# The mask of the third layer's attention scores: added on VectorE between PSUM and SBUF, in place of a TensorE matmul of identity and mask

## Chip, cores and metric

The kernel runs on 8 cores of one Trainium2 chip, in two dies of four (cores 0 to 3 and 4 to 7). The cores share the batch and nothing else: each takes 16 of the 128 samples, and they don't talk to one another. The time is that of the slowest core on the device, in microseconds (us).

## What is computed

Four graph layers stand one on top of another, each of the form `x = x + L(relu(layernorm(x)))`. x has 128 samples of 128 nodes with 256 features; adj (128 x 128) holds the edges and is the same for all samples. The change is in the third layer (`L2_gnn` in the reference), which is attention with 4 heads of 64, with the scores of node pairs without an edge masked out:

```python
def _L2_gnn_ref(x, adj, wq, bq, wk, bk, wv, bv, wo, bo):
    q = (x @ wq.T + bq).reshape(b, n, H, HD).transpose(0, 2, 1, 3)
    k = (x @ wk.T + bk)...                   # the same, and v
    scores = jnp.einsum('bhnd,bhmd->bhnm', q, k) / jnp.sqrt(jnp.float32(HD))
    scores = jnp.where(adj[None, None] == 0, -jnp.inf, scores)
    attn = jnp.nan_to_num(jax.nn.softmax(scores, axis=-1), nan=0.0)
    out = jnp.einsum('bhnm,bhmd->bhnd', attn, v)
    ...
    return out @ wo.T + bo
```

The layers around it are: a two-stage graph attention with an MLP (`L0`, the dearest in matmuls), a graph attention with 4 heads (`L1`), and a bilinear one (`L3`). All of them have a masked softmax too.

## The kernel before, in words

**Units and stages.** A core's 16 samples are 8 units of 2 samples (G = 2, T = 256 columns). A unit goes through three stages in the code: A is the first layer, B holds the second and third (`l` = 1 and 2 in `bx`, `bp`, `b_exp`, `b_total`, `b_norm`), C the fourth. Every matmul of weights is done three times with operands split in a high and a low part (`three`, L397 to L399), which is most of TensorE's time.

**Order.** There are no loops over the work on an engine. Each engine has one list, written out by hand, such as `s_l2(4); m2(6, 0); m2(6, 1); h1(7, 0); h2(6); ...`, and runs it strictly in order; the eight units are interleaved in it, with stages A, B and C of different units in flight together. Semaphores tie the engines: `full` says that a job's PSUM bank is written, `taken` that it has been read out and may be claimed again. `BANK_JOBS` says which job uses which of the 8 banks, and after which other.

**The third layer's scores of one unit.** TensorE (`s_l2`, L600) claims two banks, one for each side i. A side holds the heads that lie in partitions 0 to 63 or 64 to 127 of query and key, for both samples: 4 blocks of 128 columns, 512 in all. It first puts the mask into each bank with one bfloat16 matmul of identity and `mask_ne` (L607), then adds the scores with 4 small groups per side (L612). The scores are negated (the query is scaled by `-QK_SCALE`), so a masked place gets +9e15 and the softmax takes a minimum. Then, per side g:

1. VectorE, `b_max2` (L1130): the minimum of each of the 4 blocks, read from PSUM.
2. ScalarE, `b_exp` (L827): four exponentials of 128 columns, one per block, from PSUM to the tile `bz`, with the minimum as bias. The last one releases the bank.
3. VectorE, `b_total` (L1134, L1135, L1139): sum, reciprocal, and a factor of 0 for rows without an edge.
4. GpSimd, `b_norm` (L1283): `bz` times the reciprocal.
5. TensorE, `bp` (L408): four transposes of `bz`; ScalarE, `b_pt` (L835), copies them to `bpt`; TensorE, `v_l2` (L625), multiplies by the values.

`bz` is the same tile that the second layer (l = 1) uses before; there VectorE's `b_lrelu` writes it (L1123), waits for its own `taken`, and takes the minimum from SBUF (L1126).

**Other steps that the text speaks of.** `elu_f` (L1064) and `out1_lo` (L1069) finish stage A's first half, and `m2` on TensorE waits for them. `m2` and `m2_hi` on ScalarE (L786, L791) and `m2_lo` on VectorE (L1074) prepare the input of `h2` (TensorE, the weights `hand_w`). `f_split` (L1108), `rows_2` (L1113), `rows_3` (L1119) and ScalarE's `rows_l1` (L808, L810) build the rows of the second layer's scores. The parts of the lists in which the scores stand are

```python
# VectorE
... total(4, 0); elu_u(3, 2); elu_f(3, 2); b_max2(1, 0); b_max2(1, 1); b_lrelu(2, 0); y0(3); b_lrelu(2, 1)
b_total(1, 2, 0); b_total(1, 2, 1); ...
... elu_u(6, 1); elu_f(6, 1); b_max2(4, 0); out1_lo(6, 1); b_max2(4, 1); b_lrelu(5, 0); b_lrelu(5, 1)
m2_lo(6); b_total(4, 2, 0); b_total(4, 2, 1); ...
# ScalarE
... b_exp(4, 2, 0); b_exp(4, 2, 1); m2(6); m2_hi(6)
```

Of the kernel before, what the change touches and what calls it, by code (L numbers as in the profile page):

```python
# [43 lines left out]
def gnn_stack_kernel(nc, ins, out):  # L44
# [22 lines left out]
    with ctx:  # L67
# [253 lines left out]
        with nc.Block() as block:  # L321
# [57 lines left out]
            def _(pe):  # L379
# [220 lines left out]
                def s_l2(u):  # L600
# [4 lines left out]
                    pe.wait_ge(*taken("2k", u))  # L605
                    for psum in sides:
                        nc.tensor.matmul(four(psum[:, :]), ident_bf[:, :], mask_ne[:, :].unsqueeze(1).to_broadcast([P, FC * G, N]), start=True, stop=False)  # L607
                    for c in range(FC):
                        for g in range(G):
                            for i, psum in enumerate(sides):  # L610
                                r = slice(i * HD, (i + 1) * HD)
                                last = nc.tensor.matmul(psum[:, (c * G + g) * N:(c * G + g + 1) * N], b_query(u)[r, c, g * N:(g + 1) * N],  # L612
                                                        b_keys(u)[r, c, g * N:(g + 1) * N], start=False, stop=(c, g) == (FC - 1, G - 1))
                                if (c, g) == (FC - 1, G - 1):
                                    last.then_inc(J["2s"].full, 1)
# [89 lines left out]
            def _(act):  # L705
# [116 lines left out]
                def b_exp(u, l, g):  # L822

                    act.wait_ge(S["b_z_max"], at(u, 2 * G, (l - 1) * G + g))
                    src = bz[bs(u)][:, g, :] if l == 1 else bank("2s", u, g)[:, :]
                    for h in range(HEADS):
                        last = nc.scalar.activation(bz[bs(u)][:, g, h * N:(h + 1) * N], src[:, h * N:(h + 1) * N], ACT.Exp,  # L827
                                                    bias=b_max[bs(u)][:, g, h:h + 1], scale=-1.0)
                    last.then_inc(S["b_exp"] if l == 1 else J["2s"].taken, 1)

# [97 lines left out]
            def _(dve):  # L928
# [199 lines left out]
                def b_max2(u, i):  # L1128
                    dve.wait_ge(*full("2s", u, i))
                    nc.vector.tensor_reduce(b_max[bs(u)][:, i, :], four(bank("2s", u, i)[:, :]), AX, ALU.min).then_inc(S["b_z_max"], 1)  # L1130

                def b_total(u, l, g):
                    dve.wait_ge(*((S["b_exp"], at(u, G, g)) if l == 1 else taken("2s", u, g)))
                    link(nc.vector.tensor_reduce(b_sum[bs(u)][:, g, :], four(bz[bs(u)][:, g, :]), AX, ALU.add))  # L1134
# [236 lines left out]
```

## Time and profile before

| | |
|---|---|
| time, three runs | 407.68, 409.34, 411.98 us (median 409.34) |
| the profiled execution | span 407.1 us on its slowest core, core 2; the cores have 399.7 to 407.1 |
| its own time | not listed apart; the median of the runs is 2.2 us over its span |
| TensorE busy | 363.8 us (89%), 2704 matmuls |
| weight loads | 327.4 us (80%) |
| VectorE busy | 298.5 us (73%), 721 instructions |
| ScalarE busy | 265.3 us (65%), 612 instructions |
| GpSimd busy | 113.4 us (28%), 153 instructions |

The span runs from the first to the last instruction on one core. A busy share is an average over the whole span: the first 60 us belong to loads and weights, the last 60 to the last units, and between them the eight units overlap. Matmuls are pipelined and their ends are modelled, so a busy TensorE may still be waiting for a few tenths of a microsecond here and there. A list runs in order, so one late input holds back all that stands behind it.

### The profile page before, as it was taken

To read this page: it belongs to the slowest core of one execution; us is meant where nothing else is said; L and a number is where in the kernel's file an instruction comes from. 1 tells how busy PE (TensorE), PEld (TensorE's weight loads), DVE (VectorE), ACT (ScalarE), POOL (GpSimd) and SP (SyncE) were. 2 spreads that over 40 slices of the span, in tenths; PEclk is the share of its full clock that TensorE was granted. 3 is DMA by queue.
4 is the path that set the end of the run, shared out by engine and by line. 5 is a ranking of instruction groups with operands and counts; after the bars stand their busy time and mean duration, and the time that the engine had idled before them with its cause. 6 is when DMAs were issued, how large, how long until landed. Compare 5 with 4: busy or idle time off the path is not lost.

```text
span 407.1 us, 7398 instructions; the slowest of 8 cores (399.7 to 407.1 us)
## 1 busy us (share of the span) xinstructions
PE 363.8 (89%) x2704; PEld 327.4 (80%) x2704; DVE 298.5 (73%) x721; ACT 265.3 (65%) x612; POOL 113.4 (28%) x153
## 2 busy tenths in 40 slices
PE   4996999897889999999997999999999898588774
PEld 4995898785888999899897889988889697477562
DVE  5347746958976996999769977889699977763442
ACT  2375556678678958884896498678768845743431
POOL 1003001423221450334323433411352433340320
PEclk9787899999999999999999999999999999998897
DMA  6975110000000000000000000000000000000001
GB/s 139 284 136 199 27 52 2 0 2 0 2 2 1 2 0 2 0 3 26 2 2 1 2 26 2 1 28 2 0 2 2 26 2 2 1 27 0 26 2 52
DMA packets 12114, 11.03 MB, mean 27 GB/s; under 512 B 2992, under 2 KB 10800, under 8 KB 12080
## 3 DMA queue, kind: packets, MB, share of 16 engines
q1 hardware_dynamic: 12080, 10.57, 9.5%
q8 instruction: 22, 0.36, 0.4%
q14 instruction: 12, 0.10, 0.1%
HBM read 8.47 MB, written 2.10 MB: 26 GB/s over the span
## 4 chain that ended last, share of the span: by engine, by line
PE 54%; DVE 23%; ACT 7%; SPq 4%; issue 4%; POOL 4%; DMA 3%; POOLq 0%; DVEq 0%
PE bank L397 11%; PE bank L398 10%; PE bank L399 10%; PE bank L408 6%; DMA x<-in_x 3%; PE bank L590 2%; PE bank L422 2%; PE bank L501 2%; PE bank L423 2%; PE bank L625 2%; DVE b_sum L1134 2%; DVE b_st L1003 1%; DVE o L1056 1%; POOL b_rs L1259 1%; SPq L332 1%
## 5 line engine op out<-in xcount | busy, mean ns | idle before, releaser
L1283 POOL TENSOR_TENSOR bz_even<-bz_even,b_inv 128x512 f32<-128x512 f32 x16 | 17.5, 1098 | 47.3 <-DVE b_inv L1139 33.1
L1272 POOL TENSOR_TENSOR az<-az,a_inv 128x256 f32<-128x256 f32 x16 | 10.8, 674 | 55.3 <-DVE a_inv L1049 55.2
L397 PE MATMUL bank<-fc_w_hi,a_mid_hi 128*128 128x512 f32 x64 | 25.8, 404 | 0.0
L399 PE MATMUL bank<-fc_w_hi,a_mid_lo 128*128 128x512 f32 x64 | 25.0, 391 | 0.0
L398 PE MATMUL bank<-fc_w_lo,a_mid_hi 128*128 128x512 f32 x64 | 25.0, 390 | 0.0
L726 ACT ACTIVATE o<-bank,mlp_b 128x256 f32<-128x256 f32 x32 | 13.4, 470 | 13.5 <-PE bank L399 13.5
L397 PE MATMUL bank<-a_in_hi,mlp_w_hi 128*128 128x256 f32 x64 | 19.4, 302 | 1.5 <-DVE a_in_lo L1030 1.5
L1257 POOL TENSOR_TENSOR b_ve<-b_mv,eps_t 128x2 f32<-128x2 f32 x16 | 4.0, 251 | 56.3 <-DVE b_mv L1007 56.3
L397 PE MATMUL bank<-a_mid_hi,mlp_w_hi 128*128 128x256 f32 x64 | 18.7, 292 | 0.2 <-DVE a_mid_lo L1069 0.2
L399 PE MATMUL bank<-a_in_hi,mlp_w_lo 128*128 128x256 f32 x64 | 18.6, 291 | 0.0
L398 PE MATMUL bank<-a_in_lo,mlp_w_hi 128*128 128x256 f32 x64 | 18.6, 291 | 0.0
L1283 POOL TENSOR_TENSOR bz_odd<-bz_odd,b_inv 128x512 f32<-128x512 f32 x12 | 12.4, 1040 | 21.1 <-DVE b_inv L1139 18.0
L1036 DVE TENSOR_TENSOR a_mid_lo<-o,a_mid_hi 128x512 fp32r<-128x512 f32 x16 | 11.0, 695 | 9.7 <-ACT a_mid_hi L731 9.7
L398 PE MATMUL bank<-a_mid_lo,mlp_w_hi 128*128 128x256 f32 x64 | 18.1, 283 | 0.0
L399 PE MATMUL bank<-a_mid_hi,mlp_w_lo 128*128 128x256 f32 x64 | 18.1, 283 | 0.0
L501 PE MATMUL bank<-apt,ah 128*128 128x128 f32 x128 | 17.4, 289 | 0.0
L501 PEld LDWEIGHTS bank<-apt,ah 128*128 128x128 f32 x128 | 16.7, 207 | 0.1
L1056 DVE SCALAR_TENSOR_TENSOR o<-bank,o 128x512 f32<-128x512 f32 x24 | 16.3, 680 | 0.0
L775 ACT ACTIVATE a_in_hi_float<-a_in_hi_float 128x512 f32<-128x512 f32 x16 | 10.1, 632 | 7.8 <-DVE a_in_hi_float L1055 7.6
L745 ACT ACTIVATE ah<-bank 128x512 f32<-128x512 f32 x16 | 9.5, 596 | 8.2 <-PE bank L399 8.0
L408 PE MATMUL bank<-ident,bz_even 128*128 128x128 f32 x64 | 9.6, 277 | 5.7 <-POOL bz_even L1283 5.6
L397 PEld LDWEIGHTS bank<-a_in_hi,mlp_w_hi 128*128 128x128 f32 x64 | 12.8, 200 | 1.7 <-issue 1.7
(438 smaller groups left out, 1433.3 us busy)
## 6 DMA issues: line engine op xcount, KB each, us to landing
x<-in_x SPq DMA_DIRECT2D x8, 256.0 KB, 4.9
out<-x SPq DMA_DIRECT2D x8, 256.0 KB, 2.1
bz_even<-in_w_mlp SPq DMA_DIRECT2D x1, 512.0 KB, 6.2
bz_odd<-in_w_fcT SPq DMA_DIRECT2D x1, 512.0 KB, 8.7
bt_even<-in_w_fcT SPq DMA_DIRECT2D x1, 512.0 KB, 10.1
bpt_even<-in_w_fc SPq DMA_DIRECT2D x1, 512.0 KB, 9.8
bpt_odd<-in_w_fc SPq DMA_DIRECT2D x1, 512.0 KB, 10.5
bt_odd<-in_w_mlp SPq DMA_DIRECT2D x1, 512.0 KB, 9.3
```

The costliest lines, as they stand in the source:

```text
L397: nc.tensor.matmul(psum, lhs[0], rhs[0], start=start, stop=False)
L398: nc.tensor.matmul(psum, lhs[0], rhs[1], start=False, stop=False)
L399: return nc.tensor.matmul(psum, lhs[1], rhs[0], start=False, stop=stop)
L408: last = nc.tensor.transpose(psum[:, i * P:(i + 1) * P], s, ident[:, :])
L501: last = nc.tensor.matmul(psum[:, i * T + g * N:i * T + (g + 1) * N], ah[u % A_UNITS][:, g, c * P:(c + 1) * P], apt[u % A_UNITS][:, g * N: ...
L726: last = nc.scalar.activation(o1[u % A_UNITS][:, m, :], bank("m1", u, j)[:, i * T:(i + 1) * T], ACT.Relu, bias=mlp1_b[:, m:m + 1])
L745: nc.scalar.activation(ah[u % A_UNITS][:, g, :], bank("h1", u, g)[:, :], ACT.Copy).then_inc(J["h1"].taken, 1)
L775: nc.scalar.activation(aE(u, k % 2), aE(u, k % 2), ACT.Exp).then_inc(S["a_e2"], 1)
L1036: nc.vector.tensor_tensor(a_mid[1][u % A_UNITS][:, r, :], o1[u % A_UNITS][:, r, :], a_mid[0][u % A_UNITS][:, r, :], ALU.subtract).then_inc ...
L1056: nc.vector.scalar_tensor_tensor(out=aR(u, k % 2), in0=bank(name, u, j)[:, :], scalar=0.0, in1=aR(u, k % 2), op0=ALU.max, op1=ALU.add).the ...
L1272: nc.gpsimd.tensor_tensor(z, z, spread(a_inv[u % A_UNITS][:, :]), ALU.mult).then_inc(S["a_norm"], 1)
L1283: nc.gpsimd.tensor_tensor(z, z, spread(b_inv[bs(u)][:, g, :]), ALU.mult).then_inc(S["b_norm"], 1)
```

## The change

TensorE no longer puts the mask into the banks; the first score matmul of each block starts the accumulation anew. VectorE adds the mask on the way from PSUM to `bz`, releases the bank with that, waits for its own result and takes the minimum from `bz`. ScalarE's exponentials now work in place on `bz`, in both layers alike, and signal `b_exp` in both. For the first side of unit 0 VectorE also waits until the masks are made. The lists and the assignment of banks stay as they are.

```diff
                     pe.wait_ge(*taken("2k", u))
-                    for psum in sides:
-                        nc.tensor.matmul(four(psum[:, :]), ident_bf[:, :], mask_ne[:, :].unsqueeze(1).to_broadcast([P, FC * G, N]), start=True, stop=False)
...
-                                                        b_keys(u)[r, c, g * N:(g + 1) * N], start=False, stop=(c, g) == (FC - 1, G - 1))
+                                                        b_keys(u)[r, c, g * N:(g + 1) * N], start=True, stop=True)
...
                 def b_exp(u, l, g):
-                    src = bz[bs(u)][:, g, :] if l == 1 else bank("2s", u, g)[:, :]
+                    z = bz[bs(u)][:, g, :]
                     for h in range(HEADS):
-                        last = nc.scalar.activation(bz[bs(u)][:, g, h * N:(h + 1) * N], src[:, h * N:(h + 1) * N], ACT.Exp,
+                        last = nc.scalar.activation(z[:, h * N:(h + 1) * N], z[:, h * N:(h + 1) * N], ACT.Exp,
                                                     bias=b_max[bs(u)][:, g, h:h + 1], scale=-1.0)
-                    last.then_inc(S["b_exp"] if l == 1 else J["2s"].taken, 1)
+                    last.then_inc(S["b_exp"], 1)
...
                 def b_max2(u, i):
                     dve.wait_ge(*full("2s", u, i))
-                    nc.vector.tensor_reduce(b_max[bs(u)][:, i, :], four(bank("2s", u, i)[:, :]), AX, ALU.min).then_inc(S["b_z_max"], 1)
+                    if (u, i) == (0, 0):
+                        dve.wait_ge(consts_ready, 2)
+                    z = four(bz[bs(u)][:, i, :])
+                    nc.vector.tensor_tensor(z, four(bank("2s", u, i)[:, :]), mask_ne[:, :].unsqueeze(1).to_broadcast([P, FC * G, N]), ALU.add) \
+                        .then_inc(J["2s"].taken, 1)
+                    dve.wait_ge(*taken("2s", u, i))
+                    nc.vector.tensor_reduce(b_max[bs(u)][:, i, :], z, AX, ALU.min).then_inc(S["b_z_max"], 1)
 
                 def b_total(u, l, g):
-                    dve.wait_ge(*((S["b_exp"], at(u, G, g)) if l == 1 else taken("2s", u, g)))
+                    dve.wait_ge(S["b_exp"], at(u, 2 * G, (l - 1) * G + g))
```

## Rows read from the trace of the kernel before

**Rows 1.** Cores: span from first to last instruction, mean granted TensorE clock.

```profile
core 2: 407.1 us, clock 0.964
```

**Rows 2.** The page: busy time by engine, and the chain that ended last.

```profile
PE 363.8 (89%) x2704; PEld 327.4 (80%) x2704; DVE 298.5 (73%) x721; ACT 265.3 (65%) x612; POOL 113.4 (28%) x153
...
PE 54%; DVE 23%; ACT 7%; SPq 4%; issue 4%; POOL 4%; DMA 3%; POOLq 0%; DVEq 0%
```

**Rows 3.** Windows of 20 us: length, busy PE, PEld, DVE, ACT, POOL, clock, DMA.

```profile
300.00:320.00 20.00, 19.51 (x161) 17.91 (x160) 18.90 (x44) 16.25 (x39) 5.61 (x8) 1.00 0.00 1
```

**Rows 4.** The chain in order of time (start, length), at unit 0's scores.

```profile
125.27 0.43 PE bank L607 x2
```

**Rows 5.** The chain at unit 1's scores.

```profile
165.61 1.20 DVE b_max L1130 x2
...
167.44 0.69 DVE b_max L1126
...
172.33 1.04 POOL bz_odd L1283
```

**Rows 6.** Groups by line and shape: busy us, mean ns of one | idle before.

```profile
L1064 DVE SCALAR_TENSOR_TENSOR ah<-a_in_hi_float,o 128x512 f32<-128x512 f32 x8 | 6.1, 760 | 0.5
...
L1130 DVE TENSOR_REDUCE b_max<-bank 128x4 f32<-128x512 f32 x16 | 10.4, 683 | 4.1 <-PE bank L612 4.1
...
L827 ACT ACTIVATE bz_even<-bz_even,b_max 128x128 f32<-128x128 f32 x32 | 10.1, 406 | 0.4 <-DVE b_max L1126 0.4
...
L827 ACT ACTIVATE bz_even<-bank,b_max 128x128 f32<-128x128 f32 x32 | 9.0, 371 | 1.6 <-DVE b_max L1130 1.5
...
L1055 DVE TENSOR_SCALAR a_in_hi_float<-a_in_hi_float 128x512 f32<-128x512 f32 x16 | 8.1, 503 | 4.9 <-ACT a_in_hi_float L771 4.9
...
L1123 DVE SCALAR_TENSOR_TENSOR bz_even<-bank,bt_even 128x512 f32<-128x512 f32 x8 | 5.5, 683 | 1.5 <-ACT bt_even L820 1.5
```

**Rows 7.** Timeline (start, length, [idle before]) after unit 0's scores.

```profile
135.37 2.04 POOL L1283 TENSOR_TENSOR bz_odd<-bz_odd,b_inv 128x512 f32<-128x512 f32 x2
...
137.23 0.60 PE L408 MATMUL bank<-ident,bz_odd 128*128 128x128 f32 x4
```

**Rows 8.** Timeline of VectorE at unit 2's scores.

```profile
196.57 0.69 DVE L1130 TENSOR_REDUCE b_max<-bank 128x4 f32<-128x512 f32 x1 [0.17 <-PE bank L612]
197.61 0.41 DVE L1119 TENSOR_SCALAR b_in_hi_lo_odd<-b_in_hi_lo_odd,head_s,head 128x256 fp32r<-128x256 f32 x1 [0.35 <-ACT b_in_hi_lo_odd L810]
```

**Rows 9.** Timeline of GpSimd and TensorE after unit 2's scores.

```profile
200.37 2.18 POOL L1283 TENSOR_TENSOR bz_even<-bz_even,b_inv 128x512 f32<-128x512 f32 x2 [7.72 <-DVE b_inv L1139]
...
202.12 0.66 PE L408 MATMUL bank<-ident,bz_even 128*128 128x128 f32 x4
```

**Rows 10.** Timeline of three engines around unit 4's scores.

```profile
277.04 0.69 DVE L1069 TENSOR_TENSOR a_mid_lo<-o,a_mid_hi 128x512 fp32r<-128x512 f32 x1
...
278.37 1.14 ACT L827 ACTIVATE bz_even<-bank,b_max 128x128 f32<-128x128 f32 x4 [0.25 <-DVE b_max L1130]
...
280.40 0.63 ACT L791 ACTIVATE a_in_hi<-o 128x512 fp32r<-128x512 f32 x1
...
281.06 0.69 DVE L1074 TENSOR_TENSOR a_in_lo<-o,a_in_hi 128x512 fp32r<-128x512 f32 x1
...
282.08 0.28 PE L397 MATMUL bank<-hand_w_hi,a_in_hi 128*128 128x256 f32 x1
```

**Rows 11.** The chain at unit 5's scores.

```profile
312.64 1.02 ACT bz_odd L827 x4
...
316.58 1.09 DVE a_in_lo L1074
```

**Rows 12.** Timeline of VectorE after unit 6's scores.

```profile
345.15 0.48 DVE L1108 SCALAR_TENSOR_TENSOR b_in_hi_lo_last<-bank,neg_lo,bf_last 128x256 fp32r<-128x256 f32 x1 [0.90 <-PE bank L399]
```

**Rows 13.** Timeline of VectorE and GpSimd at unit 7's scores.

```profile
374.98 1.29 DVE L1130 TENSOR_REDUCE b_max<-bank 128x4 f32<-128x512 f32 x2 [0.84 <-PE bank L612]
...
378.12 2.18 POOL L1283 TENSOR_TENSOR bz_last<-bz_last,b_inv 128x512 f32<-128x512 f32 x2 [9.63 <-DVE b_inv L1139]
```

## Prediction

> **What bounds the kernel now.** I read the cores first, then the busy shares and the chain, then each unit's scores. Core 2 is the slowest, its span is 407.1 us [rows 1]. The median of the three runs is 409.34 us, so 2.2 us lie outside the span. I make the sum against the span of 407.1 and add the 2.2 at the end. By busy shares TensorE is first with 89%, VectorE has 73%, ScalarE 65% [rows 2]. That suggests that work should leave TensorE. The chain that ended last says less: TensorE holds 54% of it and VectorE 23% [rows 2]. The queues are written out by hand and run in order, so TensorE is full in most stretches only because everything arrives in time, and where it does not, the chain goes through VectorE. In the stretch from 300 to 320 us VectorE is busy 18.90 of 20 us [rows 3]. There an added instruction has almost no idle time to go into. So the question is where, unit by unit, the added VectorE work meets the chain.
>
> **The prices.** TensorE loses two matmuls of identity and mask per unit. On the chain the pair takes 0.43 us [rows 4]; over 8 units that is 3.4 us less TensorE work. On VectorE each side (two per unit, 16 in all) becomes a pair: an addition from PSUM to SBUF, a wait for its own result, and the reduction. The kernel already has that very pair in the first layer of attention: two reductions from PSUM in a row, begun at 165.61, take 1.20, which is 0.60 each; then L1123 begins at 166.81 and its reduction L1126 runs from 167.44 for 0.69, to 168.13, so the pair takes 1.32 [rows 5]. A side therefore costs 1.32 - 0.60 = 0.72 us more, a unit 1.44 us, all units 11.5 us. The trace has no addition with a bfloat16 mask that is repeated four times. Its nearest rows are 683 ns (L1123, one operand from PSUM, one from SBUF), below it 503 ns (L1055, one operand) and above it 760 ns (L1064, two operands from SBUF) [rows 6]. I take 683 because operands and shape are the nearest; the ends are 0.18 less and 0.08 more per addition. The reduction moves from PSUM, where one lasts 683 ns [rows 6], to SBUF, where L1126 lasts 0.69 us [rows 5], so nothing. ScalarE's exponentials now read SBUF: 406 instead of 371 ns [rows 6], four per side, so 0.14 us per side, 0.28 per unit.
>
> On the reduction the Trainium skill differs from the row. "Perfetto Trace Analysis", section "Optimizing Scalar/DVE Operations", gives VectorE an access overhead of about 60 ns on SBUF and 125 on PSUM, so each reduction would get some 65 ns shorter. With the 9 or so reductions that lie on the path below, the estimate by that page would be 0.6 us lower. The rows show no such difference, so I don't use it.
>
> The banks of the scores are released after the addition and no longer after the exponentials, so earlier. I give that nothing, since no wait on these banks is on the chain. The new wait for the mask in unit 0 costs nothing: it was made long before the first scores at 125 us [rows 4].
>
> **Unit by unit.** The gain counts where TensorE's own queue is the chain before the scores; the loss counts as far as the delay on VectorE exceeds the time by which its consumer was early. I follow each delay to the next TensorE instruction that waits for it.
>
> Unit 0. The mask pair is on the chain [rows 4], so TensorE is 0.43 early. Nine VectorE steps later the total of unit 1's first layer comes about 1.0 late (part of the 1.44 goes into VectorE's idle time before the first reduction). GpSimd's pair of normalisations that ran from 135.37 for 2.04 us ended its first one at 136.4, and the transposes that read it began at 137.23 [rows 7], 0.8 later, of which I take 0.1 for the hand-over. 1.0 against 0.7: TensorE stalls, and goes on about 0.3 us later than before, its 0.43 spent.
>
> Unit 1. Both reductions are on the chain themselves, and the chain stays on VectorE until GpSimd's normalisation at 172.33 [rows 5]. TensorE's gain before it is in no one's way. The whole 1.44 us arrives: +1.4.
>
> Unit 2. TensorE is again early by 0.43. Of the 1.44 about 0.7 goes into idle time: VectorE had waited 0.35 ahead of L1119 between the two reductions, and the first reduction itself waited 0.17 for the scores [rows 8]. The normalisations that began at 200.37, two in 2.18 us, then end the first 0.7 later, at 202.1, and its transposes (202.12 [rows 9]) come at about the old time: +0.1.
>
> Unit 3. Before its scores TensorE waits for VectorE anyway, so no gain. Its probabilities are not needed for many microseconds, and its neighbours (m2_lo of unit 5, rows_3 of unit 4) were early by about as much as they are delayed, by my reading of the timeline there to 0.2 us: +0.1, the least supported of the eight terms.
>
> Unit 4. The queue of VectorE has elu_f, b_max2(4, 0), out1_lo (L1069 at 277.04), b_max2(4, 1) [rows 10]. TensorE waits for L1069; that moves by 0.5. Then the second exponentials, at 278.37, must wait for the second maximum. It comes at 279.6, so they end at 280.9, and behind them in ScalarE's queue stands m2_hi (L791 at 280.40), which moves by 1.3, with it m2_lo (L1074 at 281.06), for which TensorE's hand-layer matmuls wait. They began at 282.08 [rows 10], 0.3 after it was done; with 0.1 to 0.2 of that for the hand-over the slack is 0.1 to 0.2: +1.2, which takes in the 0.5.
>
> Unit 5. The chain runs through the first four exponentials at 312.64, and then through b_total, v_bias and m2_lo (L1074 at 316.58 [rows 11]). The first maximum comes 0.72 later, the exponentials take 0.14 more; the second maximum and rows_3 push the first b_total back by 1.1 us. All of it reaches m2_lo: +1.1.
>
> Unit 6. TensorE is 0.43 early. VectorE had waited 0.90 us ahead of L1108 [rows 12], which takes in most of the 1.44. The rest delays ScalarE's rows of unit 7 a little: +0.3.
>
> Unit 7. TensorE is 0.43 early and the reductions start at once, at 374.98 for 1.29 us [rows 13]. From there all is a chain: the first maximum 0.72 later, the first exponentials 0.14, the second maximum 1.44 and its exponentials 0.14. The second total starts when they end, at 378.55, its reduction, reciprocal and mask of empty rows take 1.25, and the second of the normalisations that began at 378.12 (two in 2.18 us [rows 13], so the second at 379.2) begins at 379.8: +0.6.
>
> Sum: 0.3 + 1.4 + 0.1 + 0.1 + 1.2 + 1.1 + 0.3 + 0.6 = 5.1 us. 407.1 + 5.1 = 412.2, with 2.2 outside the span **414.4 us**, 1.2% slower. Some ten additions lie on that path, so the ends of their price give 1.8 less and 0.8 more. The idle times that I set against the delays may be off by some 0.2 in each of six units. The forecast's own range is 411.5 to 416.5.
>
> **The rivals.** (A) Everything on VectorE is hidden, because TensorE is the busiest engine: 8 times 0.43 is a gain, 409.34 - 3.4 = 405.9 us. For it speaks 89% against 73% [rows 2]; against it, the chain of unit 1, which holds both reductions [rows 5]. The Trainium skill points this way: "Perfetto Trace Analysis", section "Identifying the Most-Contended Engine", says that the engine with the highest occupancy is the one to relieve first. By the rows that engine is TensorE, and the stretches say otherwise. 8 in 100.
>
> (B) The slack takes in all but unit 1. The old chain loses the mask pair in units 0, 2, 6 and 7 (4 times 0.43 = 1.7) and gains 1.4: 409.0 us, no change. For it speaks that only unit 1's reductions are on the chain by name. It decides if ScalarE's queue in units 4 and 5 can take the later maximum, that is, if m2_hi moves by less than 0.2 us. 25 in 100.
>
> (C) The delays add up in every unit, since VectorE has no idle time to give: 8 times (1.44 + 0.28) less 3.4 is 10.4, so 419.7 us. VectorE's 18.90 of 20 us speaks for it [rows 3], its idle 0.90 in unit 6 against it [rows 12]. 15 in 100.
>
> **How the numbers follow.** The forecast has 52 in 100. A measurement of this kernel tells a change from none at about 1%, 4.1 us, so slower begins at 413.4. Of the forecast's range some two thirds lie above it: 0.35, with (C) 0.15, gives 0.50. The other third (0.17), (B) and half of (A) lie within 1%: 0.46. The half of (A) beyond it is 0.04. The range of 8 in 10 takes in (B) and most of the way to (C), since there the six idle times are all too large: 408 to 419.
>
> **What would show it.** Right: L607 gone, 16 additions of about 0.68 us at the place of b_max2, exponentials at 0.40 instead of 0.37; VectorE's busy time up by 11 us and TensorE's down by 3 to 5; a stall of TensorE ahead of the transposes of bz in unit 1, of over 1 us where it was under 0.2; m2_lo of units 6 and 7 (L1074) later by over 1 us after the scores. Wrong: an addition well over or under 0.68 us; the delay of unit 4 taken in ahead of m2_hi; or a granted clock that falls in the middle after a stall, which the trace of before shows at 1.00 on this core in the stretch of rows 3, and for which I have put in nothing.

## The result, and the profile after

The changed kernel takes 415.46 us (median of 4 runs, 414.89 to 416.96), the kernel before took 408.52 beside it (4 runs): ratio 1.0187, 95% interval 1.0154 to 1.0221. It is slower: by 6.9 us at the medians, by 6.3 to 9.0 by the interval, where 5.1 were forecast. Ratios, here and below, are of undisturbed executions alone, without those in which a whole die of four cores was slowed.

The slowest core of the profiled execution, its busy shares and its chain (they answer to [rows 1, 2]):

```profile
core 3: 413.8 us, clock 0.963
...
PE 363.9 (88%) x2688; PEld 327.1 (79%) x2688; DVE 310.4 (75%) x737; ACT 268.3 (65%) x612; POOL 113.4 (27%) x153
...
PE 43%; DVE 30%; ACT 10%; issue 5%; SPq 4%; POOL 4%; DMA 3%; POOLq 0%; DVEq 0%
```

VectorE has 12 us more work: the 16 additions (10.9 us), and 0.9 us by which two of its other instructions became longer, as the section on units 6 and 7 shows. The chain has moved from TensorE (54% to 43%) to VectorE (23% to 30%) and ScalarE (7% to 10%). TensorE's busy time has not fallen (363.8 to 363.9) although 16 matmuls of 0.4 us are gone. The likely reason, not shown by a run of its own, is that more of the others ran at the lower clock: the median core has a mean granted clock of 0.970 before and 0.962 after.

The groups by line and shape (busy us, mean ns of one | idle before), as in [rows 6]:

```profile
L825 ACT ACTIVATE bz_even<-bz_even,b_max 128x128 f32<-128x128 f32 x64 | 20.3, 390 | 4.3 <-DVE b_max L1134 3.9 <-DVE b_max L1124 0.4
...
L1134 DVE TENSOR_REDUCE b_max<-bz_even 128x4 f32<-128x512 f32 x8 | 5.5, 686 | 0.3
...
L1131 DVE TENSOR_TENSOR bz_even<-bank,mask_ne 128x512 f32<-128x512 f32 x8 | 5.5, 682 | 2.4 <-PE bank L610 2.4
```

The addition lasts 682 ns (683 forecast), the reduction 686 from SBUF as against 683 from PSUM, the exponential 390 (four in a row 1.28 us, as against 1.14 [rows 10], so 0.14 more per side, as forecast). A side takes 1.32 us from the addition's start to the next instruction, as the chain shows. In order of time (start, length):

```profile
125.40 0.68 DVE bz_even L1131
126.11 0.69 DVE b_max L1134
...
165.84 0.69 DVE b_max L1134
167.16 0.69 DVE b_max L1134
...
199.69 0.70 DVE b_max L1134
...
236.10 0.69 DVE b_max L1134
...
278.86 0.69 DVE b_max L1134
...
315.48 0.69 DVE b_max L1134
...
347.39 0.70 DVE b_max L1134
...
352.55 1.19 DVE b_in_hi_lo_last L1117
...
380.68 0.69 DVE b_max L1134
```

A minimum of every unit now stands in the chain; of the units whose rows were read before, unit 1 had its minima there and unit 0 the mask matmuls [rows 4, 5].

Where TensorE stands waiting for it (its timeline, core 3: start, length, [idle before <- releaser]), one line each for units 1, 2, 3, twice for 4 and 5, twice for 6, and 7:

```profile
173.42 0.63 PE L408 MATMUL bank<-ident,bz_odd 128*128 128x128 f32 x4 [0.84 <-POOL bz_odd L1287]
...
202.73 0.27 PE L533 MATMUL bank<-mask_gt,ident_bf 128*128 128x256 bf16 x1 [0.72 <-ACT apt L739]
...
231.77 0.36 PE L422 MATMUL bank<-a_mid_hi,fa_w 128*128 128x256 f32 x1 [0.64 <-DVE a_mid_lo L1034]
...
280.20 0.39 PE L397 MATMUL bank<-a_mid_hi,mlp_w_hi 128*128 128x256 f32 x1 [1.20 <-DVE a_mid_lo L1067]
...
285.04 0.36 PE L397 MATMUL bank<-hand_w_hi,a_in_hi 128*128 128x256 f32 x1 [0.40 <-DVE a_in_lo L1072]
...
320.14 0.63 PE L408 MATMUL bank<-ident,bz_odd 128*128 128x128 f32 x4 [0.88 <-POOL bz_odd L1287]
...
321.83 0.35 PE L422 MATMUL bank<-a_in_hi,fa_w 128*128 128x256 f32 x1 [0.85 <-DVE a_in_lo L1072]
...
352.57 1.09 PE L408 MATMUL bank<-ident,bz_even 128*128 128x128 f32 x4 [3.73 <-POOL bz_even L1287]
...
353.87 0.59 PE L575 MATMUL bank<-mask_gt,ident_bf 128*128 128x512 bf16 x1 [0.21 <-DVE b_in_hi_lo_last L1117]
...
386.45 1.09 PE L408 MATMUL bank<-ident,bz_last 128*128 128x128 f32 x4 [0.68 <-POOL bz_last L1287]
```

The same waits of units 3, 4 (the first) and 6 in the kernel before (core 2):

```profile
230.31 0.36 PE L422 MATMUL bank<-a_mid_hi,fa_w 128*128 128x256 f32 x1 [0.19 <-DVE a_mid_lo L1036]
...
277.79 0.39 PE L397 MATMUL bank<-a_mid_hi,mlp_w_hi 128*128 128x256 f32 x1 [0.22 <-DVE a_mid_lo L1069]
...
348.42 0.63 PE L408 MATMUL bank<-ident,bz_even 128*128 128x128 f32 x4 [3.17 <-POOL bz_even L1283]
```

**The measure used below.** A core's start differs from run to run by some microseconds with its loads of x. So each event is timed from VectorE's v_bias of unit 0, just ahead of the first third-layer scores, and the shift of a kernel is its median over the eight cores less that of the kernel before. Up to unit 4 the cores agree within 0.1 us, but for those on which the clock fell: one core or none in most kernels, three to five in e1_both, i1_interleaved and w2_before_warm. Behind unit 5 they spread more (by 3.6 us at v_l2 of unit 6 in the kernel before), so a shift of the end may be off by half a microsecond. "Share of unit u" is what the shift grows by from the message product (v_l2) of unit u-1 to that of unit u:

| unit | forecast | shift at its v_l2 | share |
|---|---|---|---|
| 0 | 0.3 | +0.38, +0.60 at its residual | 0.6 |
| 1 | 1.4 | +2.05 | 1.45 |
| 2 | 0.1 | +2.50 | 0.45 |
| 3 | 0.1 | +2.93 | 0.4 |
| 4 | 1.2 | +4.08 | 1.15 |
| 5 | 1.1 | +5.07 | 1.0 |
| 6 | 0.3 | +6.61 | 1.5 |
| 7 | 0.6 | +7.72 | 1.1 |
| end | 5.1 | +7.54 | |

In units 0 to 6 the scores start 0.44 us earlier than the unit before left them (+2.05 to +1.61, +2.50 to +2.04, and so on): that is the removed pair of matmuls [rows 4], and it is lost again within the unit. In unit 7, behind the stretch with the low clock, the gain does not show (+6.61 to +6.58).

### The profile page after: what moved, and what is told of

Same layout as the page of the kernel before. It is cut to its first block, busy times and chain, and to the rows that moved or that the text cites. A ratio compares the mean times of both kernels' runs of the same rounds, so it can differ in the third digit from the quotient of the medians.

```text
span 413.8 us, 7383 instructions; the slowest of 8 cores (407.4 to 413.8 us)
## 1 busy us (share of the span) xinstructions
PE 363.9 (88%) x2688; PEld 327.1 (79%) x2688; DVE 310.4 (75%) x737; ACT 268.3 (65%) x612; POOL 113.4 (27%) x153
## 4 chain that ended last, share of the span: by engine, by line
PE 43%; DVE 30%; ACT 10%; issue 5%; SPq 4%; POOL 4%; DMA 3%; POOLq 0%; DVEq 0%
PE bank L397 8%; PE bank L399 8%; PE bank L398 8%; PE bank L408 5%; DMA x<-in_x 3%; PE bank L590 2%; ACT bz_even L825 2%; DVE b_max L1134 2%; DVE b_sum L1138 2%; PE bank L623 2%; DVE o L1054 2%; SPq L332 2%; PE bank L422 1%; DVE b_st L1001 1%; DVE a_in_hi_float L1053 1%
## 5 line engine op out<-in xcount | busy, mean ns | idle before, releaser
L825 ACT ACTIVATE bz_even<-bz_even,b_max 128x128 f32<-128x128 f32 x64 | 20.3, 390 | 4.3 <-DVE b_max L1134 3.9
L825 ACT ACTIVATE bz_odd<-bz_odd,b_max 128x128 f32<-128x128 f32 x48 | 15.1, 390 | 2.9 <-DVE b_max L1134 2.6
L408 PE MATMUL bank<-ident,bz_even 128*128 128x128 f32 x64 | 10.5, 296 | 6.3 <-POOL bz_even L1287 6.2
```

The costliest lines, as they stand in the source:

```text
L408: last = nc.tensor.transpose(psum[:, i * P:(i + 1) * P], s, ident[:, :])
L825: last = nc.scalar.activation(z[:, h * N:(h + 1) * N], z[:, h * N:(h + 1) * N], ACT.Exp, bias=b_max[bs(u)][:, g, h:h + 1], scale=-1.0)
```

## Experiments

### The two halves alone

e1_both puts the mask matmuls back and keeps the addition (the mask is added twice); e2_neither is the kernel before without any mask.

```
e1_both, s_l2 of the changed kernel:
+  for psum in sides:
+      nc.tensor.matmul(four(psum[:, :]), ident_bf[:, :], mask_ne..., start=True, stop=False)
   (and the scores with start=False again)
e2_neither, s_l2 of the kernel before: the same two lines removed, start=True, stop=True
```

> The changed kernel with the two mask matmuls of each unit put back, so that the mask is added twice, by TensorE and by VectorE (what is masked gets twice the offset; the rest of the computation is unchanged). It measures what taking the matmuls away brought, while VectorE's addition stays. My theory (the work lies on a chain that changes engines): the 0.43 us count only in units 0, 2, 6 and 7, where TensorE is the chain before the scores, so this is about 1.3 to 1.7 us slower than the changed kernel, some 417 us. Rival A (TensorE is the bound): 8 times 0.43 = 3.4 us slower than the changed kernel, 419 us. If the gain was hidden altogether: no difference.

> The kernel before without the two mask matmuls of each unit and with nothing in their place: the third layer's mask is left out of the computation. It is the removal alone. My theory: the chain holds the pair in units 0, 2, 6 and 7, so 1.7 us less than the kernel before at most, and somewhat less where VectorE is just behind, 1.0 to 1.7 us. Rival A: 3.4 us less. In the trace each unit's scores end 0.43 us earlier, and in units 1, 3, 4 and 5 the step after them keeps its old time.

Measured: e1_both 1.0176 (1.0112 to 1.0241), e2_neither 0.9941 (0.9905 to 0.9976). By the traces the end shifts by +9.13 us with both, +7.54 with the change, -1.36 with neither. So by the traces taking the matmuls off TensorE brings 1.4 to 1.6 us, not the 3.4 that they take there, and the addition alone costs 9.1. The timed runs bear out only the removal from the kernel before (2.4 us of 409.41, by its interval 1.0 to 3.9); e1_both cannot be told from the changed kernel by its ratio. Up to v_l2 of unit 5, where the clock has little part yet, the removal is worth 0.7 (e1_both) and 0.8 us (e2_neither). In e2_neither the gain of 0.44 appears at the scores of units 0 to 6 but stays only in units 0, 2 and 6. The matmul that was removed, from e1_both (group by line: busy us, mean ns of one):

```profile
L607 PE MATMUL bank<-mask_ne,ident_bf 128*128 128x512 bf16 x16 | 4.8, 384 | 0.0
```

### Unit 4: which queue holds the second layer's low half

Three reorderings of the changed kernel, each at unit 4:

```
e3_act_order, ScalarE:
- b_exp(4, 2, 0); b_exp(4, 2, 1); m2(6); m2_hi(6)
+ b_exp(4, 2, 0); m2(6); m2_hi(6); b_exp(4, 2, 1)
e6_unit4_lists, that, and on VectorE:
- b_lrelu(5, 0); b_lrelu(5, 1); m2_lo(6)
+ b_lrelu(5, 0); m2_lo(6); b_lrelu(5, 1)
e8_out1_first, VectorE alone:
- b_max2(4, 0); out1_lo(6, 1); b_max2(4, 1)
+ out1_lo(6, 1); b_max2(4, 0); b_max2(4, 1)
```

> The changed kernel with one step moved in ScalarE's list: the second exponentials of unit 4 stand behind m2(6) and m2_hi(6) in place of ahead of them. It tests the mechanism that I gave for unit 4: the later second maximum holds back m2_hi and with it m2_lo(6), for which TensorE waits. My theory: m2_lo(6) comes 0.6 to 1.3 us earlier than in the changed kernel, unit 4's share of the loss falls from 1.2 to about 0.5 us (what is left is out1_lo behind the first addition), and all that follows comes 0.7 us earlier: some 0.7 us less. Rival: VectorE's own queue holds m2_lo(6) (its additions and the second layer's pairs stand ahead of it), then it moves by under 0.3 us and the time stays.

> The changed kernel with both lists reordered around unit 4: on ScalarE the high half of the second layer's messages of unit 6 ahead of the second exponentials of unit 4 (as in the run with ScalarE's order alone), and on VectorE the low half ahead of the leaky relu of unit 5's second side. Theory (what the run with ScalarE's order alone left standing): VectorE's own queue held the low half, by the two additions of 0.68 us and the work behind them. Then the low half comes 0.6 us or more earlier than in the changed kernel, by the 0.68 us that one leaky relu takes, and unit 4 adds 0.5 to 0.7 us in place of 1.15; the end moves by -0.3 to -0.6 us (ratio 1.017 to 1.018). Rival: the low half is needed no sooner by TensorE than the rows behind it, which the leaky relu now delays: the low half comes earlier and unit 4 still adds 1.0 us or more.

> The changed kernel with one move in VectorE's list at unit 4: the low half of the second layer's first output of unit 6 goes ahead of the addition and minimum of the first side, in place of between the two sides. In the changed kernel TensorE's second-layer product of unit 6 waits 1.2 us for it (0.2 in the kernel before), and that is the first and larger part of what unit 4 costs. Theory: the product starts 0.9 to 1.0 us earlier against unit 4's score start; but VectorE then stands idle for the 0.7 us until ScalarE has written the high half, both sides' exponentials come 0.7 us later, and the next low half with them, so that unit 4's whole share stays at 1.0 to 1.8 us: the addition is paid in either order, since the list has no free 0.7 us there. Rival: with the product early, the rest catches up and unit 4's share falls to 0.5 us or less.

Measured: 1.0183 (1.0100 to 1.0265), 1.0155 (1.0097 to 1.0213), 1.0175 (1.0119 to 1.0232); the changed kernel's 1.0187 lies in all three intervals, so the traces have to tell. TensorE's waits in unit 4, e3_act_order first:

```profile
277.95 0.39 PE L397 MATMUL bank<-a_mid_hi,mlp_w_hi 128*128 128x256 f32 x1 [1.20 <-DVE a_mid_lo L1067]
...
282.60 0.35 PE L397 MATMUL bank<-hand_w_hi,a_in_hi 128*128 128x256 f32 x1 [0.21 <-DVE a_in_lo L1072]
```

In e6_unit4_lists:

```profile
280.66 0.39 PE L397 MATMUL bank<-a_mid_hi,mlp_w_hi 128*128 128x256 f32 x1 [1.20 <-DVE a_mid_lo L1067]
...
290.43 0.63 PE L408 MATMUL bank<-ident,bz_odd 128*128 128x128 f32 x4 [0.66 <-POOL bz_odd L1287]
```

In e8_out1_first, VectorE's step and TensorE's two waits:

```profile
277.61 0.69 DVE L1067 TENSOR_TENSOR a_mid_lo<-o,a_mid_hi 128x512 fp32r<-128x512 f32 x1 [0.70 <-ACT a_mid_hi L777]
...
278.36 0.38 PE L397 MATMUL bank<-a_mid_hi,mlp_w_hi 128*128 128x256 f32 x1 [0.67 <-DVE a_mid_lo L1067]
...
284.51 0.36 PE L397 MATMUL bank<-hand_w_hi,a_in_hi 128*128 128x256 f32 x1 [1.72 <-DVE a_in_lo L1072]
```

With ScalarE's order changed, m2_lo(6) comes only 0.19 us earlier, and unit 4's share is 0.95 us in place of 1.15. ScalarE's queue was the last to hold it, but by those 0.19 us alone: VectorE's own list stands right behind. With both lists changed m2_lo(6) comes 0.7 us earlier and TensorE no longer waits for it at all, but then waits 0.66 us for unit 5's probabilities, whose leaky relu now stands behind it, and unit 4's share is 1.4 us in place of 1.15. With out1_lo(6, 1) in front, TensorE's first wait falls from 1.20 to 0.67 us, VectorE stands idle for 0.70, and the second wait grows from 0.40 to 1.72: share 1.9 us. (The product came 0.6 us earlier, not the 0.9 to 1.0 expected, since in that order it waits for ScalarE's high half.) So in unit 4 the two additions are paid as time in VectorE's own queue. Whichever step stands behind them, its consumer on TensorE waits. No order of VectorE's list tried here had a free place for them.

### Addition next to its own reduction, or apart

i1_interleaved:

```
- add 0; min 0; add 1; min 1
+ add 0; add 1; min 0; min 1        (in all units)
```

> The changed kernel with each side's minimum taken out of the addition's step and put behind both additions: addition 0, addition 1, minimum 0, minimum 1 in place of addition 0, minimum 0, addition 1, minimum 1. The bytes and the instructions are the same; only no instruction follows directly on the one whose result it reads. Theory: the minimum right behind its own addition starts late because it waits for that addition's end to be seen (each side costs VectorE the addition's 0.68 us and some 0.7 us for the minimum); with another instruction between, VectorE is done with both sides 0.1 to 0.3 us earlier in each unit, the end moves by -0.3 to -1 us (ratio 1.015 to 1.018). Rival 1: VectorE's instructions follow each other without such a pause, and the pair takes the same time to 0.05 us: the ratio stays at 1.018 to 1.020. Rival 2: the first side's exponentials now come 0.7 us later and ScalarE, not VectorE's end, is what the unit waits for: the end moves by +1 us or more (over 1.021).

Measured: 1.0239 (1.0164 to 1.0314). That is above the changed kernel's 1.0187, though the intervals overlap; by the traces the end shifts by +10.69 us in place of +7.54. Both the theory and a form of rival 2 show, in different units. Up to unit 1 the pair is 0.26 us shorter per unit (shift at v_l2 of unit 0 +0.12 in place of +0.38, of unit 1 +1.53 in place of +2.05). An instruction that waits for the one before it on VectorE begins 0.04 us after its end, one that does not begins some 0.08 us before it. That is 0.12 us per wait, two per unit. In unit 2 the shift jumps to +3.74 (+2.50 with the change). That is a median between two groups: four cores are near +2.97, the other four at +4.5 or more, and those four have a stretch at a lower clock there. So the order itself costs about 0.5 us in this unit, and the rest comes with the clock. VectorE's rows_3 stands between the two additions. Its timeline, and TensorE's, at unit 2 of i1_interleaved:

```profile
198.16 0.41 DVE L1117 TENSOR_SCALAR b_in_hi_lo_odd<-b_in_hi_lo_odd,head_s,head 128x256 fp32r<-128x256 f32 x1 [0.61 <-ACT b_in_hi_lo_odd L808]
...
203.29 0.27 PE L533 MATMUL bank<-mask_gt,ident_bf 128*128 128x256 bf16 x1 [1.75 <-ACT apt L739]
```

rows_3 waits 0.61 us for ScalarE, with the first minimum now behind it, the first exponentials come later, and ScalarE's copies (L739) for the next scores of the first layer behind those: TensorE waits 1.75 us (0.72 with the change). Five of the eight cores have a lower clock somewhere between 195 and 225 us.

### Units 6 and 7

e4_first6 makes the change in units 0 to 5 only:

```
+ on_pe = u not in (0, 1, 2, 3, 4, 5)     (mask matmuls and the old steps where on_pe)
```

> The change in units 0 to 5 alone; units 6 and 7 have their mask from TensorE, as before the change. It measures how much of the loss lies in the last two units. By the prediction's sum they cost 0.3 + 0.6 = 0.9 us, so 0.9 us less than the changed kernel. The traces of before and after put about 2.9 us on them, of which I ascribe some 2 us to stretches in which TensorE's granted clock is at the lower level (1.2 GHz) while it runs the work behind unit 6's scores. If these stretches come from the stall that the change adds there, they go with it: about 2.9 us less than the changed kernel. If such a stretch stands there in any case, since TensorE also waits there before the change, it stays in some cores, and the difference is 1 to 2 us.

Measured: 1.0077 (1.0046 to 1.0109), end +5.77 us. Units 6 and 7 together cost 1.8 us, though in e4_first6 itself the shift still grew from +5.12 (v_l2 of unit 6) to +6.32 (scores of unit 7) with nothing changed there. Something other than the added work moves the time. The granted clock is the candidate. Windows of the changed kernel, core 3 (length, busy PE, PEld, DVE, ACT, POOL, clock, DMA):

```profile
345.00:350.00 5.00, 3.84 (x38) 3.34 (x36) 4.86 (x10) 2.77 (x9) 0.61 (x1) 1.00 0.00 0
350.00:355.00 5.00, 2.22 (x8) 1.36 (x8) 3.48 (x8) 3.46 (x10) 2.08 (x2) 0.71 0.02 5
355.00:360.00 5.00, 4.64 (x26) 3.27 (x25) 3.52 (x6) 3.18 (x8) 0.58 (x1) 0.61 0.00 0
```

TensorE waited 3.73 us (the line at 352.57 above), the clock fell from the 2.4 to the 1.2 GHz level, and four transposes took 1.09 us (0.63 on core 2 before). With the change this pause is 3.72 to 3.73 us on every core, and in the 5 us from the end of the pause the granted clock is 0.50 to 0.67 on all eight, 0.56 in the mean. In the kernel before it is 3.17 us, two cores (1 and 2) stay at 1.00 in those 5 us, the other six have 0.50 to 0.72, and the mean is 0.73. That is 0.17 of 5 us, by estimate some 0.9 us less of TensorE at full clock. The kernel before has stretches at a lower clock too, some at other places. Its windows on core 2:

```profile
350.00:360.00 10.00, 7.38 (x65) 6.27 (x63) 8.62 (x19) 5.76 (x15) 3.15 (x5) 1.00 0.08 26
360.00:370.00 10.00, 7.31 (x51) 6.90 (x51) 5.05 (x14) 3.35 (x7) 3.85 (x5) 0.86 0.01 2
370.00:380.00 10.00, 7.04 (x54) 5.58 (x53) 4.86 (x11) 4.24 (x14) 1.78 (x2) 0.97 0.00 0
380.00:390.00 10.00, 8.82 (x66) 7.96 (x67) 3.84 (x10) 3.55 (x6) 2.42 (x4) 0.83 0.08 28
```

Of the 32 windows of 10 us from 340 to 380 on the eight cores, 19 were under 1.00 before and 17 after the change, but lower ones: the mean of the 32 is 0.92 before and 0.91 after, and only after the change are some (four) below 0.80.

w1_after_warm and w2_before_warm fill TensorE's waits in this stretch with matmuls of the identity that nothing reads, in the changed kernel and in the kernel before:

```
+ def fill(psum, key):
+     for _ in range(FILL.get(key, 0)):
+         nc.tensor.matmul(psum[:, 0:P], ident[:, :], ident[:, :], start=True, stop=True)
  psum = claim(f"{l}p", u, g)
+ fill(psum, f"{l}p{u}{g}")               (and likewise behind the claims of 2y, 2x, 2q)
+ FILL = {'2p60': 14, '2y6': 10, '2x7': 5, '2q7': 6, '2p70': 10}
```

> The changed kernel with 45 more TensorE matmuls of the identity by itself (14 ahead of the message product of unit 6's last layer, 10 ahead of its output projection, 5 ahead of unit 7's third-layer transposes, 6 ahead of its queries, 10 ahead of its message product), each group into a bank that the following matmuls claim and overwrite, at places where TensorE waits in the trace of the changed kernel. Theory: units 6 and 7 add 2.5 us where 0.9 was forecast because the granted clock of TensorE falls after such pauses (0.66 in 350 to 355 us on core 2, where the same matmuls took 585 in place of 379 ns); with the pauses filled that stretch keeps its clock, the changed kernel gains 1 to 2 us (ratio to the kernel before 1.014 to 1.017), and units 6 and 7 together add no more than 1.5 us. Rival: the surplus is made by data that arrive later, whatever the clock; the fills then change nothing (1.018 to 1.020) or delay what follows them (over 1.020).

> The kernel before with the same 45 matmuls of the identity at the same places. Theory: its own stretches at a lower granted clock in the last 70 us (0.71 to 0.85 in 340 to 350 us on cores 0, 3 and 4, 0.73 in 365 to 370 us on core 2) go as well, and it gains 0.5 to 1.5 us (ratio 0.996 to 0.999). Rival: same or up to 1 us slower, since the fills take time where TensorE's wait is shorter than they are.

Measured: w1_after_warm 1.0074 (1.0029 to 1.0118), a gain of over 1%, more than expected; end +4.11 us in place of +7.54. w2_before_warm has only two times (404.99 and 406.52 us, beside a median of 408.30 for the kernel before) and so no interval; its end shifts by -1.90. Of the 64 windows from 340 to 380 of the two, none is under 1.00. The expected sign is there in both, but not the theory as I had put it. Most of what the fills give the changed kernel they give the kernel before too: up to unit 7's residual 3.6 us (+7.73 to +4.15), as against 2.5 us (from +0.99 at v_l2 of unit 5, where five of its cores had already lost a microsecond to the clock, to -1.48). So the surplus of units 6 and 7 is not the clock alone. With the clock at 1.00 in both, their traces can be compared line by line. Unit 6 in w1_after_warm (core 1), GpSimd, VectorE and TensorE:

```profile
350.39 2.18 POOL L1296 TENSOR_TENSOR bz_even<-bz_even,b_inv 128x512 f32<-128x512 f32 x2 [3.92 <-DVE b_inv L1152]
...
351.56 1.15 DVE L1126 TENSOR_SCALAR b_in_hi_lo_last<-b_in_hi_lo_last,head_s,head 128x256 fp32r<-128x256 f32 x1
...
351.48 0.66 PE L413 MATMUL bank<-ident,bz_even 128*128 128x128 f32 x4 [0.50 <-POOL bz_even L1296]
...
352.87 0.38 PE L581 MATMUL bank<-mask_gt,ident_bf 128*128 128x512 bf16 x1 [0.73 <-DVE b_in_hi_lo_last L1126]
```

and in the kernel before (core 2):

```profile
347.24 2.28 POOL L1283 TENSOR_TENSOR bz_even<-bz_even,b_inv 128x512 f32<-128x512 f32 x2 [3.80 <-DVE b_inv L1139]
...
348.21 0.40 DVE L1119 TENSOR_SCALAR b_in_hi_lo_last<-b_in_hi_lo_last,head_s,head 128x256 fp32r<-128x256 f32 x1
```

The step is rows_3(7), the last one ahead of unit 7's second-layer scores. The row of GpSimd holds two multiplies; by the single records the second began at 348.38 before and at 351.53 in w1_after_warm. Before, the step began 0.17 us ahead of it and took 0.40 us. After, ScalarE's rows, which the step needs, end 0.2 us later against the first multiply (eight exponentials have gone from 371 to 390 ns each, which is most of it), so it begins 0.03 us behind that multiply and takes 1.15 us, until just after the multiply's end. In the changed kernel itself it is the same (1.17 us, at 352.55 in the chain above). All eight cores agree: 401 to 403 ns before, 1156 to 1177 ns with the change. And in e4_first6, where unit 6 has its mask on TensorE again, the step takes 400 to 412 ns on all of them. The Trainium skill has this rule: "SBUF — State Buffer", section "Who interferes with whom", says that VectorE in one of its two-port modes and GpSimd take a shared pair of ports for a whole instruction, and that issue order decides which of them is blocked. The traces agree: 0.40 us ahead of the multiply, 1.15 behind it. That this step runs in such a mode is read from its times and not shown otherwise.

e7_rows3_scalar tests it. It is w1_after_warm with that one step on ScalarE:

```
  VectorE:  rows_2(7); b_total(6, 2, 0); b_total(6, 2, 1);
- rows_3(7);
  ScalarE:  b_exp(6, 2, 1); rows_l1(7);
+ rows_3(7);      # act.wait_ge(S["row_done"], at(7, 1, 0))
+                 # nc.scalar.activation(bX(7), bX(7), ACT.Identity, bias=head0[:, 3:4], scale=head1_s[:, 3:4])
```

> The changed kernel with the 45 matmuls of the identity by itself (the run that fills TensorE's pauses), and one step moved: the fourth head's rows of unit 7 (the in-place scale and bias of 128x256 that is VectorE's last step ahead of unit 7's scores) run on ScalarE right behind the other heads' rows. In the changed kernel that VectorE step begins 0.03 us behind GpSimd's second multiply of unit 6, lies beside it for 1.0 us and takes 1156 to 1177 ns; in the kernel before it began 0.17 us ahead of the multiply and took 403. Theory: that collision is what unit 6 costs beyond the forecast; on ScalarE the step takes 0.6 us, TensorE's score matmuls of unit 7's second layer start 0.5 to 0.6 us earlier against the start of unit 6's scores than in the run with the fills alone, and unit 6's share falls from 1.0 to 0.3 to 0.6 us. Rival: something else (GpSimd's multiply itself or the transposes behind it) holds TensorE there, and unit 6's share stays at 1.0.

Measured: 1.0036 (0.9997 to 1.0074). ScalarE and TensorE in unit 6 (core 2):

```profile
352.17 0.59 ACT L823 ACTIVATE b_in_hi_lo_last<-b_in_hi_lo_last,head,head_s 128x256 fp32r<-128x256 f32 x1
...
352.90 0.38 PE L581 MATMUL bank<-mask_gt,ident_bf 128*128 128x512 bf16 x1
```

TensorE's wait of 0.73 us ahead of L581 is gone, and the shift at unit 6's message product is +3.88 in place of +4.63. Its ratio alone does not show this (the interval overlaps that of w1_after_warm), the traces do (at that point the cores of either run agree within 0.15 us, but for one in each). The run takes the whole step off VectorE, so it does not test the order alone. But the rows of w1_after_warm do the rest: at 0.40 us the step would have ended at 351.96, ahead of the transposes' end (352.14), and TensorE would not have waited. So a step of 0.4 us that came 0.03 us too late cost 0.75.

### The kernel before, with its pauses filled

w3_before_fills and w4_fills_mask_early:

```
w3: + FILL = {'y04': 5, '2x3': 2, '2p60': 14, '2y6': 7, '2x7': 5, '2q7': 6, '2p70': 10, '3g7': 6, '3p7': 6}
w4, that, and in s_l2: for psum in [] if u in (6, 7) else sides:
+ def mask(u):
+     for i in range(2):
+         nc.tensor.matmul(four(claim("2s", u, i)[:, :]), ident_bf[:, :], mask_ne..., start=True, stop=False)
- qk(6, "2k"); qk(6, "2q")
+ mask(6); qk(6, "2k"); qk(6, "2q")     (and mask(7) ahead of qk(7, "2q"))
```

> The kernel before with 61 matmuls of the identity by itself ahead of nine waits of TensorE: the five places of the earlier run (the group ahead of unit 6's output projection cut from 10 to 7, as it ran 0.7 us past the wait it filled), and four more, at the pauses that are left in that run's trace: the transposes of unit 4's input (5) and of unit 3's third layer (2) near 220 us, and unit 7's closing layer (6 and 6) near 383 and 392 us. Theory: the kernel's remaining stretches at the lower granted clock (0.83 to 0.86 in 220 to 230 us, 0.83 in 380 to 400 us) go, and it is 1.0 to 1.6% faster than the kernel before (0.984 to 0.990). Rival: the earlier groups gave all there is, 0.992 to 0.996; or the fills push the work behind them, 0.997 and up.

> The same kernel with the mask matmuls of the third layer of units 6 and 7 taken out of the score step and put ahead of the query and key projections, where TensorE waits: the mask stays on TensorE but leaves the path to the scores. Theory: 0.44 us less from each unit's projections to its scores, 0.3 to 0.9 us off the end, so 0.1 to 0.2% below the run without it. Rival: nothing, as what follows the scores then waits for VectorE.

Measured: w3 0.9881 (0.9838 to 0.9925), 403.7 us against 407.22; w4 0.9861 (0.9818 to 0.9905), 401.79 us. Both beat both kernels. By the traces the ends shift by -4.12 and -4.85 us, so moving the masks adds 0.7 (0.4 in unit 6 and 0.3 in unit 7; the cores of each run agree within 0.15 us). With the 0.8 us of e2_neither up to unit 5 that is 1.5 us for the masks of all units, in line with the 1.4 to 1.6 above; the timed intervals don't part w3 from w4. Windows of w3 (core 6):

```profile
360.00:370.00 10.00, 9.93 (x87) 8.98 (x87) 3.41 (x9) 3.49 (x9) 2.72 (x4) 1.00 0.01 2
370.00:380.00 10.00, 8.43 (x70) 7.25 (x70) 6.27 (x13) 5.05 (x14) 3.37 (x3) 1.00 0.08 26
380.00:390.00 10.00, 8.75 (x72) 8.18 (x71) 4.45 (x13) 3.10 (x7) 2.76 (x4) 1.00 0.01 2
```

w3 also serves as the kernel before at an even clock. Against it, w1_after_warm (the change, at an even clock) is shifted by +5.09 at v_l2 of unit 5, +6.04 of unit 6, +6.65 of unit 7 and +6.64 at the residual behind it. So the work and waits of the change cost 6.6 us up to there: unit 6 0.95, unit 7 0.6. The other 0.9 us of the 7.54 are a remainder. The estimate from the 5 us behind unit 6's pause (0.56 in place of 0.73) has the same size, so the clock is its likely cause; no run changes the length of that pause alone.

## Why the forecast was right, and where it was not

The direction and the reason hold. The queues run in written order, so VectorE's added work is paid where a consumer stands waiting, and TensorE's share of busy time said little. Rival A (405.9) fell with e1_both and e2_neither: TensorE's 3.4 us are worth 1.4 to 1.6. Rival B (409.0) fell: units 0 to 5 alone cost 5.1 us. Rival C (419.7) is 4.2 us too high: units 2 and 3 took in a good part of the delay, and unit 7 some. The time, 415.46, is inside the forecast's own range and 1.1 us from the 414.4, but that flatters the sum, as the forecast started from 409.34 where the kernel before took 408.52. The sum is 5.1 against 6.9 us by the medians and 7.54 by the traces. Two of the signs named did not come: TensorE's busy time did not fall by 3 to 5 us, and its stall in unit 1 was 0.84 us, not over 1. The steps stand like this.

- **Prices.** The addition, 683 ns forecast and 682 found, the reduction unchanged, a side 0.72 us more: right. The exponentials are 390, not 406 ns each, but four in a row cost the 0.14 us more that was forecast. The lower reduction time that the page on "Perfetto Trace Analysis" would give (the Trainium skill, section "Optimizing Scalar/DVE Operations") does not appear: 683 ns from PSUM, 686 from SBUF. By the rows, then, the two are alike.
- **Units 1, 5 and 7:** 1.45, 1.0 and, at an even clock, 0.6 against 1.4, 1.1 and 0.6, in the places named (the waits at 173.42, 320.14 and 321.83, 386.45).
- **Unit 0:** 0.6 against 0.3, the term too small. TensorE did stall ahead of the transposes, by 0.40 us, and v_l2 is late by 0.38, near the forecast; 0.2 more came by the residual.
- **Unit 2, failed step:** "its transposes come at about the old time". They did not wait for the normalisation, but I had followed that one consumer only. The second exponentials also stand ahead of ScalarE's copies (L739, `rows(4, 1)`) for unit 4's second scores in the first layer. TensorE waits 0.72 us for these (at 202.73 above), and the transposes stand behind them in its queue: 0.45 in place of 0.1.
- **Unit 3, failed step:** neighbours "early by about as much as they are delayed", which I called the least supported. The 0.44 gained at the scores is lost at L422 (a wait of 0.64 us in place of 0.19, for an a_mid_lo ahead of the additions), and m2_lo(5) is shifted by 3.37 us, 0.9 more than unit 2 had left, which is over its slack. It waits 0.25 us for ScalarE's m2_hi, whose rows had waited 0.43 us for VectorE's f_split behind the two additions: 0.4 in place of 0.1.
- **Unit 4:** 1.15 against 1.2, but by another way. The step "they end at 280.9, and behind them in ScalarE's queue stands m2_hi" is true of the order in time, and decided only the last 0.19 us: e3_act_order took it out and m2_lo(6) came no more than that earlier. VectorE's own list holds it, as e6 and e8 show. The size came out because both paths carry the same additions.
- **Unit 6, failed step:** "The rest delays ScalarE's rows of unit 7 a little: +0.3". The idle 0.90 us ahead of L1108 was used up as forecast and the rows were 0.2 us late. But that 0.2 put rows_3(7) behind GpSimd's multiply: +0.7. With that step on ScalarE (e7_rows3_scalar against w3_before_fills) the shift rises from +5.05 at v_l2 of unit 5 to 3.88 + 1.41 = +5.29 at that of unit 6: 0.25, near the 0.3.
- **The clock, term left at nothing:** about 0.9 us, by subtraction. I named it as what would make the prediction wrong, though the trace of before already held such stretches behind 350 us.

Together: 5.1 + 0.3 (unit 0) + 0.65 (units 2 and 3) + 0.65 (unit 6) - 0.1 (the rest) + 0.9 (clock) = 7.5 us.

## What to carry to other kernels

In a kernel whose engines follow written lists, price an added instruction by every consumer behind it in its own queue, not by the engine's busy share, and do not count what the relieved engine is spared in full (here 1.4 to 1.6 of 3.4 us came back). Look for steps of VectorE that start close to a GpSimd operation (here 0.17 us ahead of it or 0.03 behind): their order is part of the schedule. And see where TensorE pauses before you tune its work: filling nine pauses was worth more here (1.2%) than leaving out all the mask matmuls (0.6%).

## What the runs showed that I had not expected

- A VectorE scale-and-bias of 128x256 in SBUF takes 0.40 us ahead of a GpSimd multiply, and 0.95 to 1.18 behind the start of one, depending on how much of the multiply is left. The kernel before paid for this once (970 ns at unit 3), the changed kernel twice (1133 and 1174 ns on core 3).
- Matmuls whose result nobody reads made the kernel 1.2% faster (0.9881), with the granted clock at 1.00 from 340 to 380 us, through pauses of 0.6 to 3.2 us. Without them 19 of 32 windows lay below it.
- A wait for the instruction just ahead on VectorE costs 0.12 us (i1_interleaved, units 0 and 1), so the pair of addition and reduction is 1.32 us and not 1.20.
- What stays open is why the clock falls behind a pause on one core and not behind the same pause on another. In the kernel before, the same pause of 3.17 us ahead of unit 6's transposes was followed by a stretch at 1.00 on cores 1 and 2 and by one below it on the other six, on two of which (6 and 7) the clock was already below 1.00 in the 3 us ahead of the transposes. With the change's 3.72 us all eight fell.
